# Placing the transposes of the next slot's rows ahead of the transposes of h in a mixture-of-experts kernel

**Profiler page.** How to read it: one execution, slowest core, us unless ns; L and a number is a source line. 1 busy time by engine, 2 the same in 40 slices (tenths; PEclk the granted TensorE clock), 3 DMA queues, 4 the chain that set the end, 5 groups by cost and what they waited for, 6 DMA issues and landing times.

```text
span 941.9 us, 21438 instructions
## 1 busy us (share of the span) xinstructions
PE 899.0 (95%) x5830; PEld 810.3 (86%) x5831; DVE 473.0 (50%) x1443; ACT 464.1 (49%) x1101; POOL 537.3 (57%) x456
## 2 busy tenths in 40 slices
PE   7999999999749999999999999999999999999994
PEld 6999999889638888888888888888888888888884
DVE  4778887888555444444534334433433443343341
ACT  3778878777644444333344343444434344343431
POOL 2224777767835677777655555555555555545552
PEclk9999999999879999999999999999999999999998
DMA  8684677644543455445433333333333333333331
GB/s 291 206 256 117 107 114 114 107 100 96 124 102 51 48 55 56 56 52 54 61 56 57 56 51 54 55 52 55 56 56 51 51 56 54 55 56 56 51 55 22
DMA packets 66829, 75.85 MB, mean 81 GB/s; under 512 B 10967, under 2 KB 58199, under 8 KB 66784
## 3 DMA queue, kind: packets, MB, share of 16 engines
q0 software_dynamic: 30160, 35.69, 26.3%
q1 hardware_dynamic: 36624, 39.61, 17.7%
HBM read 39.87 MB, written 35.40 MB: 80 GB/s over the span
## 4 chain that ended last, share of the span: by engine, by line
PE 65%; issue 7%; POOL 7%; ACT 7%; DVE 7%; DMA 6%; POOLq 0%; DVEq 0%; ACTq 0%
PE bank_r L1310 19%; PE bank_g L1310 18%; PE bank_x L1310 18%; PE bank_v L1450 6%; POOL packed L646 5%; DMA out<-y,kept 3%; PE bank_v L1433 3%; ACT packed L729 2%; ACT rel_sq L768 2%; DVE x L1232 1%; DVE g_lo L1203 1%; DMA xg<-tokens,kept 1%; POOL table L598 1%; DMA table<-kept,kept 1%; ACT xn L721 1%
## 5 line engine op out<-in xcount | busy, mean ns | idle before, releaser
L639 POOL DMA_INDIRECT out<-y,kept x135 | 215.0, 1592 | 184.8 <-ACT y L843 68.1
L1258 DVE TENSOR_TENSOR ht_lo<-bank_v,ht_hi 128x512 fp32r<-128x512 f32 x135 | 93.4, 692 | 208.0 <-ACT ht_hi L816 208.0
L629 POOL DMA_INDIRECT xg<-tokens,kept x135 | 134.2, 994 | 96.5 <-issue 58.2
L1262 DVE TENSOR_TENSOR h<-bank_g,h 128x512 f32<-128x512 f32 x135 | 93.3, 691 | 178.6 <-PE bank_g L1310 177.0
L1310 PE MATMUL bank_r<-w_hi,ht_hi 128*128 x540 | 164.3, 304 | 11.6 <-DVE w_lo L878 10.1
L1310 PE MATMUL bank_r<-w_hi,ht_lo 128*128 x540 | 153.3, 284 | 0.0
L1310 PE MATMUL bank_r<-w_lo,ht_hi 128*128 x540 | 153.1, 283 | 0.0
L843 ACT ACTIVATE y<-bank_r,kept 128x256 f32<-128x256 f32 x135 | 64.1, 475 | 171.4 <-PE bank_r L1310 91.2
L820 ACT ACTIVATE h<-bank_x 128x512 f32<-128x512 f32 x135 | 80.7, 598 | 90.6 <-PE bank_x L1310 90.6
L1310 PE MATMUL bank_x<-up_hi,xgt_hi 128*128 x270 | 117.8, 436 | 1.0 <-DVE xgt_lo L1129 1.0
L748 ACT CAST xgt_hi<-bank_v 128x256 fp32r<-128x256 f32 x135 | 50.5, 374 | 135.7 <-PE bank_v L1433 135.7
(11 more groups left out here) (167 smaller groups left out, 1914.3 us busy)
## 6 DMA issues: line engine op xcount, KB each, us to landing
x_in<-in_x SPq DMA_DIRECT2D x32, 256.0 KB, 5.9
up_raw<-in_w SPq DMA_DIRECT2D x16, 512.0 KB, 5.6
out<-x SPq DMA_DIRECT2D x32, 256.0 KB, 5.9
tokens<-xn SPq DMA_DIRECT2D x32, 256.0 KB, 6.5
w_raw<-in_w SPq DMA_DIRECT2D x8, 512.0 KB, 6.6
xg<-tokens,kept POOLq DMA_INDIRECT x135
out<-y,kept POOLq DMA_INDIRECT x135
table<-kept,kept POOLq DMA_INDIRECT x96, 5.8
```

The source lines that it names most:

```text
L629: pool.indirect_dma_start(xg[:, q, :], None, tokens_dram[0:rows, :], bass.IndirectOffsetOnAxis(gather_id[:, s.place(4):s.place(4) + 1], 0)) \
L639: pool.indirect_dma_start(out[:, :], bass.IndirectOffsetOnAxis(scatter_id[:, s.place(4):s.place(4) + 1], 0), y[:, q, :], None, compute_op= ...
L1258: dve.tensor_tensor(ht_lo[:, :, :], ht_ps, ht_hi[:, :, :], ALU.subtract).then_inc(htlo_ready, 1)
L1262: dve.tensor_tensor(h[:, :], up3_ps[:, :], h[:, :], ALU.mult).then_inc(h_ready, 1)
```

**Old kernel.**

| | before |
|---|---|
| median of three runs | 944.78 us (944.33 to 950.47) |
| profiled execution, its own time | 943.61 us |
| its span | 941.9 us |
| TensorE busy | 899.0 us, 95% |
| VectorE, ScalarE, GpSimd busy | 50%, 49%, 57% |
| granted TensorE clock, mean | 0.983 |
| TensorE busy in 300:350, 500:550, 700:750 us | 50.00 us of 50 each |
| granted clock in those three stretches | 1.00 each |
| TensorE's waits for gathered rows from 250 us on | 6.3 us, 2 waits |

**Computes.**

```python
def reference(x, adj, Wq, Wk, Wv, Wg, bg, W1, W3, W2):      # x (32, 256, 256), 8 experts, hidden 512
    x = x + gnn(layernorm(x), adj, Wq, Wk, Wv)              # normed adjacency-masked q k^T, times v
    xt = layernorm(x).reshape(-1, 256)                      # 8192 tokens
    top_vals, top_idx = top_k(xt @ Wg + bg, 2)
    gate_w = zeros((8192, 8)).at[rows, top_idx].add(softmax(top_vals))
    y = 0
    for w1, w3, w2, g in experts:
        h = silu(xt @ w1) * (xt @ w3)
        y = y + g[:, None] * (h @ w2)
    return x + y.reshape(x.shape)
```

**Modification.** In every slot the two transposes of the next slot's rows are issued first, ahead of the four transposes of h; the up products and the down product then follow each other directly. ScalarE's copy to xgt_hi gets a second wait, on the last up product of the slot before, since that still reads xgt_hi.

```diff
             def transposed(s):
                 wait(act, xgt_done, s.value(1, 1))
+                wait(act, up3_done, s.value())
                 act.copy(xgt_hi[:, :, :], xgt_ps).then_inc(xgthi_ready, 1)
...
                 d = s - 1
                 pe.reg_mov(down_at_w, up_at_w)
                 pe.reg_mov(up_at_w, next_at_w)
+                if (s + 1).within(SLOTS):
+                    transpose_x(s + 1)
+                    read_next(s + 1)
                 if d.within(SLOTS):
                     wait(pe, h_ready, d.value(1, 1))
                     wait(pe, htlo_ready, d.value())
...
                     mm.then_inc(up3_done, 1)
-                if (s + 1).within(SLOTS):
-                    transpose_x(s + 1)
-                    read_next(s + 1)
                 if s.is_step(0):
                     prefix(GROUPS - 2)
```

**Forecast.** TensorE, busy without a gap at full granted clock, was taken as the bound in the slots. To 945 us came about 9 us of stalls and 1 us for late rows: 955 us, 8 times in 10 between 945 and 965.

**After the run.** Change in run time: +3.6%.

The changed kernel took 979.13 us (median of four runs, 977.28 to 982.64) against 946.9 us for the kernel before in the same rounds: ratio 1.0356, 95% interval 1.0331 to 1.038. It is slower by 3.6%; 955 us were forecast, in a range up to 965.

The account below looks back on a forecast made before the run.

Parts of the forecast that it names:

- TensorE bounds the slots: In the slots TensorE is busy without a gap at full granted clock, so a new wait there can lose time.
- Grouping six transposes gains nothing: At a slot's transposes: six in one group cost no less than two and four, 0.11 us each, nothing for the switch.
- A new stall of 0.05 to 0.13 us per slot: Row transposes' weight load waits for VectorE's xgt_lo subtraction; 0.07 us on average, about 9 us over 133 slots.
- an earlier copy to xgt_hi could not help: On VectorE: ScalarE's copy may come earlier, but h holds VectorE until 708.50, so xgt_lo does not come earlier.
- The first slots and the late table entries: Rows needed about 3 us earlier: unlanded gathers hold up products, GpSimd's lead shrinks where it stores; 1 us, could be 5.
- slower: Whole kernel: 955 us against 945 us; slower by over 1% was given a chance of 0.51.

**Why the prediction was wrong.**

The main cause of the slowdown: the register load of the next slot's weight offset moved along with the row transposes to a point directly behind a wait, for VectorE's subtraction xgt_lo, that clears just in time, where TensorE's instruction stream has no lead. The load holds the stream for 0.30 us (median of its 135 records in the trace), and before the next weight load that leaves about 0.25 us in which TensorE starts nothing, in 130 of the slots. With that one load put back behind the up products, and all else as changed, the kernel took 945.8 us, 1.0037 of the kernel before in the same rounds, instead of 979.13 us and 1.0356. The 0.4% that is left was not traced further.

- **TensorE bounds the slots, at full clock, and every gap costs its time.** Right. After the change the granted clock was 1.00 in the slots as before; a slot grew by 0.25 us where a new gap of 0.25 us stood in it, and 133 slots by 33.8 us, all of the 33.6 us that the span gained.
- **Grouping six transposes gains nothing, since a switch costs nothing (0.11 us each).** Right. With the register load put back behind the up products, it took 0.57 us from the first of six transposes to the first up matmul, and the next three up matmul pitches took 0.77 us (729.67 to 730.44) where 3 x 0.23 are 0.69. Together that is 0.65 us for six transposes, 0.11 each, as in groups of two and four.
- **A new stall of 0.05 to 0.13 us per slot, 9 us in all, where the row transposes wait for VectorE's subtraction xgt_lo.** This step failed. In the changed kernel the subtraction ended 1.44 us after the last up matmul had started (726.03 against 724.59), where I took 1.55 from the profile before. I had said that an earlier copy to xgt_hi could not help since h holds VectorE. It helped: the subtraction began 0.61 us after h had begun, 0.08 us before h's end, where before it began 0.70 us after. The row transposes' weight load then came 0.11 us after the subtraction's end and 0.02 us after the last down matmul's start: just in time, with no stall of its own. With two PSUM tiles for the transposed rows in turn, where that wait asks for a subtraction one slot older, it came at the same 0.02 us.
- **What I left out: the register load.** The diff moves two calls, and I priced one. The load has no row in the printed views and cost nothing before; its record in the trace of the kernel before has its length, 0.30 us, which would have been a price. What the trace also showed was the condition: behind twelve up matmuls there was a lead of about 2 us, and behind a wait that clears in the moment of its use there would be none. I read "no stall" as the only question about that wait. Removing the wait by a second PSUM tile in another bank, with the load left between the two groups, brought the kernel to 946.56 us, which shows that the wait is the other half of the cause.
- **The first slots and the late table entries, 1 us, perhaps 5.** The direction was right and it did not count: TensorE's waits for gathered rows rose from 6.3 to 9.9 us, all ahead of the wait for the down weights in slot 1, which fell from 10.1 to 5.5 us. Both kernels began that down product within 0.2 us of each other. Later no slot waited for rows.

So "slower" was right by its sign, by luck, as it came by another way than the one that I gave: the stall that I priced at 9 us measured nothing, and the gap that I had not seen cost 33.8 us.

The Trainium skill, in "TensorE: Matmul & The Clock Gate", section "Architectural detail: the array is 16× 32×32, not 1× 128×128", gives TensorE's queue a depth of 64 instructions. The runs agree in kind, and none shows how far it fills: between the load's start and the next weight load behind it the array took up 21 weight loads and matmuls in the median in the kernel before, and 25 with the load alone moved to the slot's start, which cost nothing (944.42 us, 0.9989 to 1.0026 of the time before). In the changed kernel it was 3.

The Trainium skill, in "DMA: Bandwidth & Descriptors", section "Latency and other measured facts", gives tensor_load a floor of about 600 ns. The trace records this load as TENSOR_LOAD with 302 ns in the median (296 to 612 in the changed kernel), so here the measured figure decides.

What stays open is the 0.4% with the load put back, and what TensorE's stream does in the 0.13 us between the load's end and the weight load for h, of which the trace records 0.05 us as a wait instruction. What a second load in a row would cost no run shows. That the load first lets the matmuls ahead of it end is ruled out: in 115 of the 118 slots of the changed kernel between 300 and 900 us it had ended before they had.

**What to carry to other kernels.**

When instructions move, move none along without asking what each costs where it lands: a register load, free here behind a queue of matmuls, costs most of its 0.30 us directly behind a wait that clears just in time. A wait that costs no time itself can still take the instruction stream's lead, so put loads of registers behind a long run of matmuls (ahead of such a wait should do as well, but was not tried in the changed kernel). In the profile, idle time before a weight load put down to "issue", the same in every slot, can come from an instruction without a row. And when instructions are added to measure their cost, compare the number of instructions on the profile's page: those whose result nothing uses may not be in the program.

**What the runs showed of the hardware that I had not expected.**

- A register load took 0.30 us in TensorE's stream in each kernel (medians of 135 records: 302 to 308 ns), and no weight load written behind it began before it had ended. In the kernel before it ran 2.4 us ahead of that weight load (median), in the changed kernel 0.44 us ahead.
- A wait on a weight load held the register load behind it too: in the changed kernel that began 0.16 us after the end of the VectorE subtraction waited for.
- VectorE's subtraction began 0.61 us after a multiplication of 0.69 us had begun, when its input was ready early; with the input later, in the kernel before, it began after 0.70 us.
- A weight load that waited for VectorE began 0.13 us after the result's end in the last slot of the kernel before. The 0.11 us in the changed slots do not show the same: with two PSUM tiles for the transposed rows in turn, where the weight load waits for a subtraction one slot older, the distance was 0.11 us too.
